# Scatter of the expert answers in two parts per half, and residual tiles loaded a half ahead

## What was changed

`sums` and `downs` get a `part`: each does half of its pairs of token tiles, or half of a quarter's experts. The order on TensorE becomes: quarter 0, first part of the second half of the block before, half of quarter 1, second part, rest of quarter 1, quarter 2, first part of the first half, half of quarter 3, second part, rest of quarter 3. In the last block, quarter 3 still stands before the first half, and nothing between the parts. The wait for the transposed answers stands in the first part, now behind the bias products of two pairs and not four. Residual tiles are loaded four at a time: after the four stores of a half, each load of the next half waits for the store of its buffer; before, each store was followed by the load for the pair two further on.

```diff
@@ -1237,7 +1237,9 @@
                 for q in range(1, 4):
                     load_w2(q, 0)
                     load_w2(q, 1)
-                for i in range(2):
+                for i in range(PAIRS):
+                    if i == PAIRS - 1:
+                        sp.wait_ge(b2_low, 1)
                     load_x2(0, 0, i)
 
                 def pairs(k, h):
@@ -1245,15 +1247,13 @@
                     for i in range(PAIRS):
                         sp.wait_ge(added, ev(pair(k, h, i), 1))
                         sp.dma_start(rows(out_v, k, h, i), x2[:, i, :, :]).then_inc(x2_out[i], 16)
-                        i2, h2, k2 = (i + 2, h, k) if i + 2 < PAIRS else (i + 2 - PAIRS, 1 - h, k + h)
-                        if known(k2) and k2 >= NBLK:
-                            continue
-                        if not (known(k) and k2 == 0 and h2 == 0):
-
-                            sp.wait_ge(x2_out[i2], 16 * (2 * k2 + h2))
-                        elif i2 == PAIRS - 1:
-                            sp.wait_ge(b2_low, 1)
-                        load_x2(k2, h2, i2)
+                    h2, k2 = 1 - h, k + h
+                    if known(k2) and k2 >= NBLK:
+                        return
+                    for i in range(PAIRS):
+
+                        sp.wait_ge(x2_out[i], 16 * (2 * k2 + h2))
+                        load_x2(k2, h2, i)
 
                 def one(k, par):
                     here, before = parts(k)
@@ -1380,11 +1380,11 @@
 
             @block.tensor
             def _(pe):
-                def downs(k, par, q):
-
-                    if known(k) and k == 0:
+                def downs(k, par, q, part):
+
+                    if known(k) and k == 0 and part == 0:
                         pe.wait_ge(w2_turned, 2 * q + 2)
-                    for n in range(0, FQ, 2):
+                    for n in range(part * FQ // 2, (part + 1) * FQ // 2, 2):
                         if q == 0:
                             wait_apart(pe, wide_made, ev(k, FQ, n + 1), passed_pe)
                         at = q * FQ + n + 1
@@ -1403,14 +1403,15 @@
                                     if x == KB - 1 and c == CB - 1:
                                         mm.then_inc(down, 1)
 
-                def sums(k, h):
-
-                    if h == 0:
+                def sums(k, h, part):
+
+                    if h == 0 and part == 0:
                         pe.wait_ge(perm_cast, ev(k, 1))
                         if known(k) and k == 0:
                             pe.wait_ge(b2_low, 1)
                     at = slice(h * HW, (h + 1) * HW)
-                    for i in range(PAIRS):
+                    some = range(part * PAIRS // 2, (part + 1) * PAIRS // 2)
+                    for i in some:
                         if not (known(k) and k == 0 and h == 0):
 
                             pe.wait_ge(added, ev(pair(k, h, i) - PAIRS, 1))
@@ -1418,8 +1419,9 @@
                             who = permR[:, (2 * i + o) * P:(2 * i + o + 1) * P]
                             pe.matmul(sum_bank(i)[:, o, :], who, b2H[:, at], start=(o == 0), stop=False)
                             pe.matmul(sum_bank(i)[:, o, :], who, b2L[:, at], start=False, stop=False)
-                    pe.wait_ge(turned, ev(k, 4, 2 * h + 1))
-                    for i in range(PAIRS):
+                    if part == 0:
+                        pe.wait_ge(turned, ev(k, 4, 2 * h + 1))
+                    for i in some:
                         for o in range(2):
                             for g in range(P // G):
                                 t = 2 * i + o
@@ -1431,17 +1433,27 @@
                 def one(k, par):
                     here, before = parts(k)
                     if here:
-                        downs(k, par, 0)
+                        downs(k, par, 0, 0)
+                        downs(k, par, 0, 1)
                     if before:
-                        sums(k - 1, 1)
+                        sums(k - 1, 1, 0)
                     if here:
-                        downs(k, par, 1)
-                        downs(k, par, 2)
+                        downs(k, par, 1, 0)
+                    if before:
+                        sums(k - 1, 1, 1)
+                    if here:
+                        downs(k, par, 1, 1)
+                        downs(k, par, 2, 0)
+                        downs(k, par, 2, 1)
                         if last(k):
-                            downs(k, par, 3)
-                        sums(k, 0)
+                            downs(k, par, 3, 0)
+                            downs(k, par, 3, 1)
+                        sums(k, 0, 0)
                         if not last(k):
-                            downs(k, par, 3)
+                            downs(k, par, 3, 0)
+                        sums(k, 0, 1)
+                        if not last(k):
+                            downs(k, par, 3, 1)
 
                 blocks(pe, one)
 
```

## The computation

```python
x = x + tanh(g_xattn[0]) * xattn(layernorm(x), ctx_1024, ...)
x = x + tanh(g_ffn[0]) * ffn(layernorm(x), ...)

def ffn(x, Wc, bc, W1, b1, W2, b2):          # 32 experts, 4 sets, 32 wide inside
    grouped = x.reshape(b, s // g, g, d)
    logits = einsum('bntd,des->bntes', grouped, Wc) + bc + tie
    perm = (logits == max(logits, axis=-3, keepdims=True)).astype(x.dtype)
    permuted = einsum('bntd,bntes->bnesd', grouped, perm)
    inner = relu(einsum('bnesd,esdf->bnesf', permuted, W1) + b1)
    result_permuted = einsum('bnesf,esdf->bnesd', inner, W2) + b2
    return einsum('bnesd,bntes->bntd', result_permuted, perm).reshape(b, s, d)
```

## The kernel as it stood

| what | value |
|---|---|
| median of three runs | 1875.23 us |
| profiled execution, its own time | 1877.22 us |
| its span | 1875.4 us |
| TensorE busy, whole span | 1730.0 us (92%) |
| VectorE busy, whole span | 1158.9 us (62%) |
| ScalarE busy, whole span | 724.7 us (39%) |
| 1660 to 1850 us: TensorE, VectorE, ScalarE busy, of 190 us | 162.45, 126.59, 96.87 us |
| 1850 to 1876 us: TensorE, VectorE busy, of 26 us | 15.30, 10.52 us |
| load of a residual tile (256 KB), issue to landing, median | 3.7 us |
| store of such a tile, issue to landing, median | 2.9 us |

### Its profile

One profiled execution on the slowest core, in us unless ns is written; L12 is line 12 of the kernel. 1 busy time (PEld: TensorE's weight loads), 2 busy tenths in 40 slices (PEclk: granted clock), 3 DMA queues, 4 the chain that ended last, 5 costly groups with the idle time before them and its releaser, 6 DMA issues. The chain is left out here.

```text
span 1875.4 us, 46432 instructions
## 1 busy us (share of the span) xinstructions
PE 1730.0 (92%) x18368; PEld 1531.0 (82%) x18368; DVE 1158.9 (62%) x2096; ACT 724.7 (39%) x1459; POOL 484.2 (26%) x546
## 2 busy tenths in 40 slices
PE   8999999999999999999999999999749994688887
PEld 6899999999999989999999999898638773556564
DVE  4566666666766666666666666665414442666665
ACT  3343344343443433434434433434114442445452
POOL 0234223233223242232332232432213311101110
PEclk9999999999999999999999999999769997799999
DMA  6122232222222222322222222221393225945554
GB/s 196 54 73 79 90 103 90 72 72 83 99 99 78 72 78 86 104 93 72 72 82 94 98 85 72 72 82 40 104 278 105 69 68 105 170 131 150 128 156 125
DMA packets 190768, 186.44 MB, mean 99 GB/s; under 512 B 76320, under 2 KB 154656, under 8 KB 186528
## 3 DMA queue, kind: packets, MB, share of 16 engines
q1 hardware_dynamic: 190656, 184.74, 33.2%
HBM read 135.16 MB, written 49.55 MB: 98 GB/s over the span
## 5 line engine op out<-in xcount | busy, mean ns | idle before, releaser
L480 POOL TENSOR_TENSOR ctxL<-ctx_raw,ctxH 125x512 fp32r<-125x512 f32 x192 | 253.5, 1355 | 36.6 <-ACT ctxH L568 36.6
L728 PE MATMUL ps<-probsTL,ctxH 125*128 125x224 f32 x768 | 216.2, 282 | 0.0
L496 ACT ACTIVATE probs<-ps,exp_shift 128x750 f32<-128x750 f32 x64 | 56.7, 886 | 403.8 <-DVE exp_shift L601 403.8
L730 PE MATMUL ps<-probsTH,ctxH 125*128 125x224 f32 x768 | 210.7, 274 | 0.0
L729 PE MATMUL ps<-probsTH,ctxL 125*128 125x224 f32 x768 | 210.1, 274 | 0.0
L473 POOL TENSOR_TENSOR x<-x,out_bias_row 128x512 f32<-128x512 f32 x64 | 81.1, 1289 | 454.4 <-DMA x<-in_x 446.4
L1400 PE MATMUL ps_down<-w2T,hidden_wide 64*64 64x128 f32 x3584 | 127.1, 288 | 64.5 <-DVE w2T L1333 35.8
L1400 PEld LDWEIGHTS ps_down<-w2T,hidden_wide 64*64 64x64 f32 x3584 | 108.7, 141 | 86.6 <-issue 82.5
L728 PE MATMUL ps<-ctxTL,atH 128*96 128x376 f32 (+1 forms) x512 | 172.6, 337 | 0.9 <-DVE x L638 0.9
L1314 ACT ACTIVATE stage<-ps_down 128x512 f32<-128x512 f32 x224 | 120.8, 627 | 132.5 <-PE ps_down L1400 125.0
L729 PE MATMUL ps<-ctxTH,atL 128*96 128x376 f32 (+1 forms) x512 | 171.1, 334 | 0.0
(11 more groups left out here) (141 smaller groups left out, 4086.3 us busy)
## 6 DMA issues: line engine op xcount, KB each, us to landing
ctx_raw<-in_ctx SPq DMA_DIRECT2D x32, 1500.0 KB
x_pairs<-x_scratch SPq DMA_DIRECT2D x56, 256.0 KB, 3.7
out<-x_pairs SPq DMA_DIRECT2D x56, 256.0 KB, 2.9
tok<-halves_scratch SPq DMA_DIRECT2D x3, 3584.0 KB, 29.0
xn<-in_x SPq DMA_DIRECT2D x32, 256.0 KB, 3.1
x<-in_x SPq DMA_DIRECT2D x32, 256.0 KB, 4.3
x_scratch<-x SPq DMA_DIRECT2D x32, 256.0 KB, 2.1
halves_scratch<-token_halves SPq DMA_DIRECT2D x32, 256.0 KB, 2.9
```

The lines of the kernel that those rows point to most:

```text
L480: pool.tensor_tensor(ctxL[:, c, :], ctx_raw[1 - par][:, c, :], ctxH[:, c, :].bitcast(F32), ALU.subtract).then_inc(ctx_low, 1)
L496: act.activation(probs[0:n, q, :].rearrange("p (a b) -> p a b", b=KH), score_view(q), ACT.Exp, bias=shift[0:n, q, 1:2], scale=SCALE, accum ...
L728: pe.matmul(out, lh, rl, start=first, stop=False)
L730: return pe.matmul(out, lh, rh, start=False, stop=last)
```

## A guess before measuring

The prediction took TensorE as nearly full in the last stage (busy 162.45 of 190 us). About 6 us in the blocks plus 5 us at the end, with transpose terms cancelling, gave 11 us: 1864.5 us, range 1856 to 1872.

## On the chip

Change in run time: -1.1%.

The kernel after the change takes 1854.07 us (median of four runs, 1850.82 to 1856.86), beside 1874.97 us before it in the same session: a ratio of 0.9886, 95% interval 0.9865 to 0.9907.

The account below looks back on a forecast made before the run.

Parts of the forecast that it names:

- VectorE's waits for loads: Last stage, 1660 to 1850 us: 52.3 us in 20 waits for residual tiles, mostly slack, so most won't come back.
- The ring of four banks that ScalarE evicts: Blocks of the last stage: two more breaks per block each spare about one 0.47 us eviction wait, about 6 us.
- The end: Last additions, stores and loads: with early loads the last addition ends near 1867.5 instead of 1872.70, 5 us saved.
- Late transposes: Scatters of the last stage: TensorE's waits for them worth 3 us, taken to cancel against exposure behind halved bias products.
- the loss: First part of a split scatter: only half the bias products, about 1 of 2 us, to hide the transpose behind.
- The strongest contrary way: All 14 halves: each exposes 1 us of transpose, a further break costs as much; ends near 1882 us; slower 0.07.

## Review

### Why the forecast gain was half of the measured one

The kernel became 20.9 us faster (1854.07 us for 1874.97) where 11 us were forecast. The main cause is that the two halves of the change need each other. The early loads alone brought 0.61% (1863.38 us). Cutting the scatter in two with products of the experts between the parts, alone, brought nothing (1878.46 us, ratio 1.0015, interval 0.9997 to 1.0034). Both together brought 1.14%: the early loads are worth 0.61% without the cut and the products between, and 1.3% with them. With late loads TensorE waits 10.5 us for transposed answers in the cut scatter, with early loads not at all. With the early loads in both kernels, the products between the parts were worth 14.1 us (1854.45 us with them, 1868.55 us with the two parts adjacent, on one chip). Set against the early loads alone, cut and products together are worth less, about 10 us (ratios 0.9886 and 0.9939): the cut without products between was about 5 us slower than no cut (0.9967 and 0.9939), though the intervals overlap and no run says why.

What TensorE waited for from 1600 us to the end, in each kernel's profile, and its busy time over the whole span (us):

| kernel | evictions by ScalarE | transposed answers | additions | no named releaser | TensorE busy | profiled span |
|---|---|---|---|---|---|---|
| before | 19.4 | 6.5 | 4.2 | 9.7 | 1730.0 | 1875.4 |
| early loads alone | 19.5 | 0 | 0 | 9.7 | 1728.0 | 1860.5 |
| early loads in the last block alone | 18.7 | 7.9 | 0 | 6.6 | 1727.8 | 1866.7 |
| products between the parts alone | 14.4 | 10.5 | 2.6 | 7.0 | 1731.9 | 1874.8 |
| early loads, parts adjacent | 19.3 | 0 | 0 | 12.5 | 1730.1 | 1867.8 |
| both (the change) | 15.3 | 0 | 0 | 4.6 | 1726.7 | 1855.0 |
| both, run again | 14.7 | 0 | 0 | 4.5 | 1726.4 | 1853.6 |

Point by point:

- **VectorE's waits for loads, taken for mostly slack: this held.** From 1600 us on they fell from 69.4 to 5.5 us, and the kernel became 20.9 us faster; the early loads alone brought 0.61%, or 11.4 us.
- **The ring of four banks that ScalarE evicts: right, forecast a little too large.** Two more breaks per block were to spare one wait for ScalarE each, 6 us in all. The profiles show 4.1 us (19.4 to 15.3), and 4.6 us between the kernel with the parts adjacent and the changed one.
- **The end: right.** The forecast said 5 us for loading the last tiles early. With early loads in the last block alone the kernel took 1870.26 us, 0.27% less, or 5.1 us (interval 0.10 to 0.45%, so 2 to 8 us).
- **Late transposes: this step failed.** The forecast put TensorE's waits for transposed answers at 3 us, read from the middle of the stage, and let them cancel against a loss: with half the bias products ahead of a scatter there would be less work to hide a transpose behind. From 1600 us on these waits were 6.5 us, 3.38 us of it in one wait at 1646 us, in the second half of the first block, before the stretch that was read; the 64 products behind that wait took 5.77 us at a granted clock that had fallen to 1.2 GHz, 4.79 us elsewhere. And the loss never came: TensorE waits for no transpose in the changed kernel. Whether a transpose is late depends on VectorE, and VectorE was late because its additions waited for loads. With early loads the transpose begins when its own quarter is evicted, which leaves 0.4 us even with half the cover (its end at 1677.26, the products that read it at 1677.68). With late loads the loss is real: the wait for answers grew to 10.5 us. So the two terms didn't cancel; one part of the change took away the condition of the other's loss.
- **Gaps without a named releaser: put at nothing, without a reason.** The profile before has 9.7 us of them on TensorE, and they weren't in the sum at all. They fell to 4.6 us, and were 4.5 us in a second profile. With the parts adjacent they were 12.5 us. By these profiles they are most of the rest of the missing gain: 5.1 us between before and after.

In sum: 4.1 us from the ring, 6.5 us of answers, 5.1 us at the end (the 4.2 us of waits for additions are among these) and 5.1 us of gaps are 20.8 us, beside 20.9 us measured. The closeness is partly luck: the terms come from profiles of single executions and from one ratio, and two are left out, the waits for transposed weights, 1.6 us longer after the change, and TensorE's busy time, 3.3 us shorter for the same products. That the first three come from the change is shown by the runs that take each away. For the gaps the traces show what ends them: in all eight profiles TensorE goes on 1.2 to 1.6 us after a 16 KB transfer of the instruction queue has landed (1.8 to 2.4 us where its loop jumps back), which reads as a wait for instructions, though no run took the transfers away. Why these waits are shorter in the changed kernel isn't shown: kernels with TensorE's order of before had 9.7, 9.7 and 6.6 us of them, kernels with its new order 7.0, 4.6 and 4.5 us, one profile each. They shrank from 12.5 to 8.6 us when most of the load of the hidden values, in packets of 128 bytes, was taken away, yet the time (1865.53 us, ratio 0.9957, interval 0.9942 to 0.9972) couldn't be told from that with those packets (1868.55 us, 0.9967, interval 0.9949 to 0.9985).

The strongest contrary way named beforehand, 1 us of exposed transpose in each of 14 halves, needs VectorE late; it showed only with the late loads, and there as 4 us more of waiting for answers. Its time of 1882 us isn't what its terms give: 14 us of exposed transposes and as much for the breaks, less 11 us of gains, end near 1892 us.

### What to carry to other kernels

When a change has two parts, price each part's loss under the condition that the other part leaves, not under that of the profile before: here the loads took away the lateness that made the shorter cover a risk. Read the waits of the engine that sets the pace over the whole stage, its first block and its end too, and put every row in the sum, also those that name no releaser: the landings in the DMA records can tell what ended them. Work of another kind put between the parts of a step that the evicting engine has no share in gave that engine time to catch up here (19.4 to 14.4 us of waits, with late loads too), but time was won only once nothing else was late at the same places.

### What was not expected of the hardware

TensorE's gaps without a releaser stand at the same places of the program in several kernels, with differing lengths. Two of them in the kernel before, from TensorE's timeline (the gap is the time in brackets, ahead of the start):

```profile
1665.13 0.39 PE L1420 MATMUL ps_down<-b2L,permR 128*128 128x256 f32 x1 [3.02 <-issue]
...
1751.78 4.79 PE L1400 MATMUL ps_down<-w2T,hidden_wide 64*64 64x128 f32 x96 [5.62 <-issue]
```

And at the same two places with early loads and the parts adjacent:

```profile
1660.31 0.58 PE L1421 MATMUL ps_down<-b2L,permR 128*128 128x256 f32 x1 [2.47 <-issue]
...
1748.25 4.78 PE L1400 MATMUL ps_down<-w2T,hidden_wide 64*64 64x128 f32 x96 [5.32 <-issue]
```

The second of each pair is where the loop over the blocks jumps back, between quarter 3 of one block and quarter 0 of the next; in the changed kernel it is 4.07 us, and 3.37 us in the second profile. The first stands in code without a jump, behind a single product, and in the changed kernel no gap is listed there.

The DMA records show what ends these gaps. From 1600 us on each trace has 39 transfers of 16 KB on a queue that the profile calls "instruction". One lands at 1663.72 us, 1.41 us before the first gap above ends, and one at 1749.42 us, 2.36 us before the second ends; with the parts adjacent they land 1.58 and 1.94 us before. The eight profiles have 38 such gaps from 1600 us on: in the 30 without a jump TensorE goes on 1.19 to 1.61 us after the last landing, in the 8 at the jump 1.81 to 2.36 us after it. This reads as TensorE standing still for want of instructions; no run took the transfers away to test it. At the place without a jump the transfer began 0.7 us after the gap had begun in the kernel before, at its start with the parts adjacent, and 1.6 us ahead of it with most of the hidden values left out, where the gap was 1.10 us; that data traffic holds these transfers up fits this, but one profile of each kernel doesn't show it.

The Trainium skill, "Runtime: NRT & Kernel Launch", section "Instruction fetch mechanics", says that a taken branch can force a fetch of the target before execution goes on, and that crossing from one block of instructions to the next is mostly hidden. The traces agree with both: the gap at the jump is 3.4 to 5.6 us in eight profiles, and of the 39 transfers in each only 1 to 8 leave a gap in code without a jump, of 0.2 to 3.0 us.
